# Units' PSUM slots from three to two; z tiles and turns with tower on two alternating banks each

### What is the reference?

```
# B = 2048 rows, F = 32 features, D = 64; P = 496 pairs (i < j)
e = stack([tbl_f[ids[:, f]] for f in range(32)], axis=1)          # (2048, 32, 64)
z = sum(e, axis=-1)                                               # (2048, 32)
outer = einsum('bpd,pde,bpe->bp', e[:, II], kernels, e[:, JJ])    # (2048, 496)
h = concatenate([z, outer, dense_ctx], axis=1)                    # (2048, 544)
h = maximum(h @ W_top1 + b_top1, 0.0)                             # 512 wide
h = maximum(h @ W_top2 + b_top2, 0.0)                             # 256 wide
y = h @ W_top3                                                    # (2048, 1)
```

### What does the change do?

The slots of `ps_t` go from three to two (six banks to four). `ps_z` and `ps_x` get two banks each, taken in alternation: a z tile waits for the copy of the tile before the last, and a turn or a tower step for the emptying of the one before the last. In the order, the first step of a tower may now follow a turn behind the same burst. Sizes, counts and instructions of all engines are as before.

```
-TSLOTS = 3
+TSLOTS = 2
...
-            if may_turn(c, u):
+            turns = may_turn(c, u)
+            if turns:
                 turn()
-            elif towers:
+            if towers and (not turns or len(towers) == len(TOWER)):
                 tower()
...
-        ps_z = ctx.enter_context(nc.psum_tensor("ps_z", [P, CHUNK], F32))
-        ps_x = ctx.enter_context(nc.psum_tensor("ps_x", [P, STACK], F32))
+        ps_z2 = ctx.enter_context(nc.psum_tensor("ps_z", [P, 2, STACK], F32))
+        ps_x2 = ctx.enter_context(nc.psum_tensor("ps_x", [P, 2, STACK], F32))
+
+        def aux_bank(event):
+            return ps_x2[:, AUX[event] % 2, :]
+
+        def z_bank(k):
+            return ps_z2[:, k // ZBURSTS % 2, 0:CHUNK]
...
-                if AUX[event] > 0:
-                    pe.wait_ge(aux_emptied, AUX[event])
+                if AUX[event] > 1:
+                    pe.wait_ge(aux_emptied, AUX[event] - 1)
...
-                if k % ZBURSTS == 0 and k > 0:
-                    pe.wait_ge(z_copied, k // ZBURSTS)
+                if k % ZBURSTS == 0 and k >= 2 * ZBURSTS:
+                    pe.wait_ge(z_copied, k // ZBURSTS - 1)
+                ps_z = z_bank(k)
...
```

More of the change, by code:

```diff
@@ L370, in turn @@
                 aux_free(("turn", g))
+                ps_x = aux_bank(("turn", g))
                 for r in range(2):
@@ L380, in turn_extra @@
                 aux_free(("extra", s))
+                ps_x = aux_bank(("extra", s))
                 for t in range(STILES):
@@ L387, in turn_cross @@
                 aux_free(("cross turn", s))
+                ps_x = aux_bank(("cross turn", s))
                 for t in range(STILES):
@@ L447, in layer1 @@
                 aux_free(("h1", s, n))
+                ps_x = aux_bank(("h1", s, n))
                 for k in K_ORDER:
@@ L453, in layer1 @@
                         pe.wait_ge(aux_emptied, AUX[turn_of_k] + 1)
-                    ins = pe.matmul(ps_x[:], w1_sb[:, k, n * P:(n + 1) * P], z_tile(k, s),
+                    ins = pe.matmul(ps_x, w1_sb[:, k, n * P:(n + 1) * P], z_tile(k, s),
                                     start=(k == K_ORDER[0]), stop=(k == K_ORDER[-1]))
@@ L459, in layer2 @@
                 aux_free(("h2", s, n))
+                ps_x = aux_bank(("h2", s, n))
                 for k in range(H1 // P):
@@ L462, in layer2 @@
                         pe.wait_ge(aux_emptied, AUX[("h1", s, k)] + 1)
-                    ins = pe.matmul(ps_x[:], w2_sb[:, k, n * P:(n + 1) * P], h1_sb[:, k, :],
+                    ins = pe.matmul(ps_x, w2_sb[:, k, n * P:(n + 1) * P], h1_sb[:, k, :],
                                     start=(k == 0), stop=(k == H1 // P - 1))
@@ L469, in layer3 @@
                 aux_free(("y", s))
+                ps_x = aux_bank(("y", s))
                 for k in range(H2 // P):
@@ L572, in copy_x @@
                         act.wait_ge(cross_product_ready, c * CROSS + last_cross(q) + 1)
-                act.copy(x_sb[:, g % XSLOTS, :, :].rearrange("p r n -> p (r n)"), ps_x[:]).then_inc(aux_emptied, 1)
+                act.copy(x_sb[:, g % XSLOTS, :, :].rearrange("p r n -> p (r n)"), aux_bank(("turn", g))).then_inc(aux_emptied, 1)
             def copy_turned(event, bank):
                 filled(event)
-                act.copy(turned_sb[:, bank - ZFULL, :], ps_x[:]).then_inc(aux_emptied, 1)
+                act.copy(turned_sb[:, bank - ZFULL, :], aux_bank(event)).then_inc(aux_emptied, 1)
             def copy_z(k):
@@ L581, in copy_z @@
                 act.wait_ge(sums_done, k + 1)
-                act.copy(z_sb[:, tile, c % ZSLOTS, :], ps_z[:]).then_inc(z_copied, 1)
+                act.copy(z_sb[:, tile, c % ZSLOTS, :], z_bank(k)).then_inc(z_copied, 1)
             def sum_cross(v, half):
@@ L599, in relu @@
                 filled(event)
-                act.activation(out, ps_x[:], ACT.Relu, bias=bias).then_inc(aux_emptied, 1)
+                act.activation(out, aux_bank(event), ACT.Relu, bias=bias).then_inc(aux_emptied, 1)
             def store_y(s):
@@ L605, in store_y @@
                     act.wait_ge(y_stored, 16 * STILES * s)
-                act.copy(y_sb[:], ps_x[:, 0:P]).then_inc(aux_emptied, 1)
+                act.copy(y_sb[:], aux_bank(("y", s))[:, 0:P]).then_inc(aux_emptied, 1)
                 act.wait_ge(aux_emptied, AUX[("y", s)] + 1)
```

### What did one profiled run look like?

The page is one execution under the profiler, slowest core; times in us unless marked ns, Lnnn a source line. Parts: engine busy times, 40 slices in busy tenths (PEclk is TensorE's granted clock), DMA queues, the critical chain, the costliest instruction groups (busy, mean ns, idle before and its releaser), DMA issues.

```text
span 865.5 us, 20848 instructions
## 1 busy us (share of the span) xinstructions
PE 816.3 (94%) x7232; PEld 493.0 (57%) x7232; DVE 632.1 (73%) x644; ACT 557.3 (64%) x4221; POOL 484.0 (56%) x518
## 2 busy tenths in 40 slices
PE   0489999999999999999999999999999999999977
PEld 0246566666665656566666655656556665555532
DVE  0358888888888876778788877687778887765710
ACT  0054998777776766567877765567677775565541
POOL 6777777777777547772477547771477636000000
PEclk9889999999999999999999999999999999999999
DMA  3456111111111101110011101110011101000000
GB/s 80 147 173 190 28 27 29 28 27 29 30 27 29 22 16 28 29 27 9 17 29 29 23 17 28 27 29 8 17 28 28 27 14 26 1 2 2 1 1 0
DMA packets 22554, 28.77 MB, mean 33 GB/s; under 512 B 10785, under 2 KB 11569, under 8 KB 22449
## 3 DMA queue, kind: packets, MB, share of 16 engines
q0 software_dynamic: 16384, 16.81, 10.9%
q1 hardware_dynamic: 6032, 10.62, 3.7%
q10 hardware_dynamic: 32, 0.01, 0.0%
HBM read 27.40 MB, written 0.01 MB: 32 GB/s over the span
## 4 chain that ended last, share of the span: by engine, by line
PE 92%; POOL 4%; issue 2%; ACT 1%; DMA 1%; DVE 0%; DVEq 0%; POOLq 0%
PE ps_t L414 41%; PE ps_z L441 20%; PE ps_t L430 13%; PE ps_x L454 8%; PE ps_x L374 4%; PE ps_x L463 3%; POOL x_rows L344 3%; POOL octet L344 2%; ACT cross_product L594 0%; ACT h_sb L600 0%; DMA x_rows<-tbl,ids_sb 0%; PE ps_x L389 0%; PE ps_x L382 0%; DMA ids_sb<-ids 0%; PE ps_x L473 0%
## 5 line engine op out<-in xcount | busy, mean ns | idle before, releaser
L594 ACT ACTIVATE cross_product<-cross_product 128x64 f32<-128x64 f32 x2048 | 490.3, 243 | 11.5 <-DVE cross_product L544 7.7
L532 DVE TENSOR_TENSOR product<-ps_t,x_sb 128x1024 f32<-128x1024 f32 x320 | 379.7, 1216 | 152.2 <-PE ps_t L414 152.2
L344 POOL DMA_INDIRECT x_rows<-tbl,ids_sb x384 | 362.3, 944 | 207.0 <-issue 109.4
L414 PE MATMUL ps_t<-x_sb,k_sb 64*128 64x256 f32 x3072 | 388.5, 391 | 2.7 <-DVE cross_product L544 2.0
L594 ACT ACTIVATION_READ_ACCUMULATOR cross_product<-cross_product 128x1 f32 x2048 | 387.7, 189 | 0.0
L414 PEld LDWEIGHTS ps_t<-x_sb,k_sb 64*128 64x128 f32 x3072 | 282.7, 187 | 124.6 <-issue 42.0
L441 PE MATMUL ps_z<-product,selector 128*32 128x256 f32 x3072 | 186.3, 383 | 1.7 <-DVE product L529 1.7
L544 DVE TENSOR_TENSOR cross_product<-ps_t,octet 128x1024 f32<-128x1024 f32 x128 | 155.2, 1213 | 6.1 <-PE ps_t L430 4.3
L441 PEld LDWEIGHTS ps_z<-product,selector 128*32 128x32 f32 x3072 | 90.2, 110 | 99.1 <-issue 46.0
L344 POOL DMA_INDIRECT octet<-tbl,ids_sb x128 | 121.0, 945 | 42.1 <-issue 38.2
L430 PE MATMUL ps_t<-kc_sb,x_sb 64*128 64x512 f32 x512 | 136.2, 611 | 0.0
(11 more groups left out here) (27 smaller groups left out, 145.6 us busy)
## 6 DMA issues: line engine op xcount, KB each, us to landing
k_sb<-kg SPq DMA_DIRECT2D x12, 512.0 KB, 4.4
x_rows<-tbl,ids_sb POOLq DMA_INDIRECT x384
octet<-tbl,ids_sb POOLq DMA_INDIRECT x128, 2.5
kc_sb<-kc SPq DMA_DIRECT2D x4, 512.0 KB, 5.7
w_sb<-w SPq DMA_DIRECT2D x1, 1280.0 KB, 10.1
w_sb<-w SPq DMA_DIRECT2D x1, 512.0 KB, 10.9
y<-y_sb ACTq DMA_DIRECT2D x16, 0.5 KB
ids_sb<-ids SPq DMA_DIRECT2D x1, 192.0 KB, 5.2
```

What stands on the lines that cost most here:

```text
L344: nc.gpsimd.indirect_dma_start(rows[:, t, f * D:(f + 1) * D], None, tables[4 * q + f], bass.IndirectOffsetOnAxis(ap=ids_sb[:, c // 2, n:n ...
L414: ins = pe.matmul(ps_t[:, bank + side, h * CHUNK:(h + 1) * CHUNK], k_sb[rows, u, h, :], x_row(c, left // 2)[rows, :], start=True, stop=True)
L532: ins = dve.tensor_tensor(product[:, v % PSLOTS, :, :], terms, right.to_broadcast([P, 4, CHUNK]), ALU.mult)
L594: ins = act.activation(terms, terms, ACT.Copy, accum_out=cross_sb[:, s % 2, c % 2 * TILES + t, at:at + 1])
```

### How fast was the old version?

| | before |
|---|---|
| time, median of 3 | 868.45 us |
| the profiled execution's own time | 867.19 us |
| its span | 865.5 us |
| granted TensorE clock, mean | 0.991 |
| PE (TensorE matmul) busy | 816.3 us (94%) |
| DVE (VectorE) busy | 632.1 us (73%) |
| ACT (ScalarE) busy | 557.3 us (64%) |
| POOL (GpSimd) busy | 484.0 us (56%) |
| chain that ended last: PE, POOL | 92%, 4% |

### What did the forecast say?

TensorE was taken to set the time in the kernel's body, with VectorE close behind. The terms summed as 868 + 106 - 5 = 969 us; the forecast was 968 us, range 925 to 1,000.

### What happened to the run time?

The edit cost 13.4% of the run time.

| | before | after |
|---|---|---|
| time, median | 868.48 us | 984.58 us (983.12 to 985.61) |
| ratio, 95% interval | | 1.1337 [1.1323, 1.1352] |
| span of the profiled execution | 865.5 us | 981.4 us |
| granted TensorE clock, mean | 0.991 | 0.991 |
| PE busy | 816.3 us (94%) | 876.4 us (89%) |

What follows compares the result with a forecast made beforehand.

Steps and rivals of the forecast that it cites:

- TensorE fills slots faster than VectorE empties them ahead of a burst: Inside a burst: TensorE fills a slot in about 1.0 us, a VectorE multiplication takes 1.22 us; the third slot allows run-ahead.
- 1.2 us for a burst: Fills and sums of each burst in steady state: two slots instead of three cost 1.2 us.
- 88 of 96 bursts: Bursts expected to pay, as the first chunk also waits for gathers: 88 x 1.2 = 106 us more.
- 0.9 were worked out from the trace: Last unit before a burst's sums: it waits for the cross's slot until 407.32, ending near 408.3, not 407.39 us.
- 0.3 were added with no row: At the next sums: VectorE enters with less work waiting and idles longer, so about 0.9 us was taken as 1.2.
- gains 4.7 us: Last tower: the second bank removes seven waits of about 0.78 us, except the last, on data: 4.7 us less.
- the second z bank gives nothing: Sums into z: no gain, as a z tile's first burst comes several units after the last one's copy.
- a smaller first term: Slot loss over the kernel's bursts: 88 x 1.2 = 106 us more.
- The way to the other side: VectorE's idle 152.2 us absorb the lost run-ahead; only the tail counts: 863 us; chances: faster 0.05, same 0.01.

### Why was the prediction right, and where its terms were off?

The main cause is the slot taken away: with only the number of slots lowered from three to two the kernel took 992.44 us against 867.19 us, more than the whole change costs (984.58 against 868.48 us). The second banks and the order give a little back.

- Forecast: TensorE fills slots faster than VectorE empties them ahead of a burst (the sums behind every four units), and the third slot lets it run ahead. This held. With VectorE's multiplications cut from 1.22 to 0.42 us the changed kernel took 837.50 us and the one with three slots 844.32 us, so the loss needs VectorE's long hold of a slot, which it keeps while it multiplies. In one stretch of the changed kernel's trace, fills start just behind VectorE's releases: 406.61, 407.73 and 409.06 us, after multiplications that end at about 406.5, 407.68 and 409.00. The Trainium skill, Perfetto Trace Analysis, section Optimization Strategy, says that the same gap repeating on the engine that should be saturated can mean that there isn't enough SBUF or PSUM for the next tile. The trace agrees, with 229 us of weight-load waits for VectorE where there were 70 us, and 60.1 us of matmul waits for it where there were 2.0 us.
- Forecast: 1.2 us for a burst, on 88 of 96 bursts, as the first chunk also waits for gathers: 106 us. This is the term that was mis-sized, in both factors. With only the slots lowered to two, 94 of the 95 stretches from one burst's sums to the next paid, 1.33 us each on average, 124.9 us in all. Only the last stretch, with two units and no cross, paid nothing. The gathers shielded nothing behind the first burst: its sums start at 50.60 us before and 50.28 us with two slots, and by the 13th burst's sums, a chunk later, the loss is 16.0 us.
- Within the 1.2 us, 0.9 were worked out from the trace and 0.3 were added with no row, for VectorE idling longer in the sums. Adding them brought the size nearer, but by luck: the time from the sums to the first fill did not change (2.45 us in a stretch before and after), and VectorE had already been waiting for that fill before (0.70 us there, 1.70 us after) and started 1.18 us behind its start before (402.66 to 403.84) and 1.19 us after (404.14 to 405.33), so its longer idling cost nothing there. The rest came in the fills. In a stretch that lost 1.32 us, VectorE needed 3.67 us for two units and the cross (405.33 to 409.00) where it had needed 3.48 us (403.84 to 407.32), as the cross's fill now came late; and the last fill led to the sums 1.12 us after its release (409.00 to 410.12), not 1.0 us.
- Forecast: the last tower (the layers for the last 512 rows) gains 4.7 us, seven waits of 0.78 us less the last. It gains 6.9 us (36.4 to 29.5 us). Eight steps had waited, not seven, and the two waits on data fell too, from 0.68 to 0.24 us ahead of the first layer and from 0.78 to 0.45 us at the last. Most of the difference is in what a wait is worth. A step of the first layer started 5.34 us after the one before (837.16 to 842.50 us) and now 4.29 us (957.59 to 961.88): 1.05 us less, not the 0.78 us of the idle column, which counts from where the record of a matmul ends. The Trainium skill, Perfetto Trace Analysis, section Tensor Engine Instruction (MATMUL, LD_WEIGHTS), says that the profiler estimates a matmul's end rather than observing it. The trace agrees: the last four matmuls of a step are on record for 1.88 us, and the next step started 1.71 us after them (960.17 to 961.88), which is 0.17 of the 0.27 us.
- Forecast: the second z bank gives nothing. It was not tried alone, but the trace before shows none of TensorE's sums waiting for ScalarE's copy of z, so no wait was seen there that it could take away. All second banks and the order together bring the last burst's sums forward by 1.8 us (951.80 us with only the slots lowered, 950.00 us with the whole change), though the order alone, with three slots and single banks, costs 2.6 us. Of the 1.8 us, 1.3 are there by the 13th burst, before any tower step (159.45 and 158.16 us). With the short multiplications the changed kernel was 2.4 us later there than the three-slot one (143.06 and 140.67 us), so that part is not shown to come from the banks.
- The sum by spans: 124.6 us by the last burst's start, less 1.8 us, less 6.9 us, is 115.9 us, the difference of the two spans (981.4 - 865.5). The forecast of about 100 us (its sum gave 969 us, its last line 968 us) had the same make-up with a smaller first term; the tower's gain, taken too small as well, hid a little of the miss.
- The way to the other side, VectorE's idle time absorbing the lost lead, did not happen: that idle time rose from 152.2 to 251.2 us. It lies behind the sums, where VectorE has nothing to multiply until TensorE has filled a slot, and not where TensorE waits for one.

### What carries over to other kernels?

Between a producer and a consumer of like speed, how many slots are needed can hang on the pauses of both and not on their mean load: with VectorE at 73% busy, a third slot was still worth 125 us, because it let TensorE fill on while VectorE still held the other slots, and VectorE caught up while TensorE ran the sums. Before taking a buffer from such a pair, walk one period of the trace with the smaller number of slots, each fill from its release on, multiply by the number of periods, and count out only those for which a row shows another wait in place of the new one. The second banks paid here where steps follow each other directly: that was the last tower, 6.9 us.

### What did the hardware show besides?

- In these kernels the idle time of weight loads overstates the loss and that of matmuls understates it. In the changed kernel matmuls of fills waited 60.1 us for VectorE, while the missing slot alone costs 125 us:

```profile
PE ps_t L425 <- DVE product L547: 36.5, 100, 0.5
...
PE ps_t L441 <- DVE product L547: 13.6, 30, 0.5
...
PE ps_t L425 <- DVE cross_product L559: 5.9, 18, 2.0
PE ps_t L425 <- DVE product L544: 3.3, 14, 0.3
...
PE ps_t L441 <- DVE product L544: 0.8, 2, 0.5
```

With two slots and the short multiplications, PEld showed 43.4 us of waits for VectorE ahead of unit fills, and yet PE showed no wait for these multiplications ahead of a fill:

```profile
PEld ps_t L425 <- DVE product L542: 43.4, 88, 0.5
```

- A multiplication of 256 elements took 425 ns and one of 1,024 took 1,222 ns, so by a straight line about 160 ns do not depend on the size (425 less 256 x 797 / 768; an estimate from these two, and the same line gives 691 ns for 512 elements, which took 680 to 684 ns). Smaller pieces would release the first part of a slot earlier; what they would cost was not tried.
- The order's change alone put a burst late by up to 15.8 us in mid-kernel (740.28 against 724.47 us for the 85th), and by only 2.3 us at the last: tower steps had moved ahead of those bursts. A difference in mid-kernel is a loss only once both kernels have done the same work.
